# A graph network on one core: where segments that cross edge tiles are joined

**Trace summary.** One profiled execution on the slowest core, in us unless ns is written; L12 is line 12 of the kernel. 1 busy time (PEld: TensorE's weight loads), 2 busy tenths in 40 slices (PEclk: granted clock), 3 DMA queues, 4 the chain that ended last, 5 costly groups with the idle time before them and its releaser, 6 DMA issues. The chain is left out here.

```text
span 9628.1 us, 111163 instructions
## 1 busy us (share of the span) xinstructions
PE 5189.4 (54%) x30605; PEld 4726.4 (49%) x30605; DVE 4891.4 (51%) x9021; ACT 4055.0 (42%) x8645; POOL 4838.6 (50%) x5080
## 2 busy tenths in 40 slices
PE   2676665555555545555554555553555553555554
PEld 2666664455555435555543444443444442454453
DVE  5555555344444444444444444444555554555556
ACT  1555554444444334444432222223455443455553
POOL 4555553444444354444445555545555554555554
PEclk6666666777777667777766766766677776677776
DMA  2555553455555445555544555543444442444443
GB/s 73 148 147 147 147 147 102 122 174 172 175 173 174 138 144 174 175 175 175 175 123 138 158 158 157 160 135 86 117 121 128 120 121 76 117 121 122 122 121 97
DMA packets 1716456, 1337.17 MB, mean 139 GB/s; under 512 B 384532, under 2 KB 1558707, under 8 KB 1715844
## 3 DMA queue, kind: packets, MB, share of 16 engines
q1 hardware_dynamic: 1516020, 836.71, 29.7%
q0 software_dynamic: 199824, 493.36, 19.1%
HBM read 911.50 MB, written 417.86 MB: 138 GB/s over the span
## 5 line engine op out<-in xcount | busy, mean ns | idle before, releaser
L912 PE MATMUL bank<-s_msg,s_hot 128*128 128x144 f32 (+1 forms) x9408 | 2102.5, 383 | 2977.5 <-ACT s_part L797 2268.0
L739 POOL DMA_INDIRECT s_rows<-kv_tab,src_col x2346 | 2217.3, 945 | 2152.8 <-DVE s_msg L1062 1446.5
L912 PEld LDWEIGHTS bank<-s_msg,s_hot 128*128 128x128 f32 x9408 | 1763.7, 265 | 3101.1 <-ACT s_part L797 2331.4
L739 POOL DMA_INDIRECT s_rows<-xl_tab,src_col x1564 | 1504.4, 962 | 1268.9 <-DVE s_msg L1062 792.1
L887 PE MATMUL bank<-s_qwin,s_hot_t 128*128 128x128 f32 (+1 forms) x9408 | 1750.6, 345 | 148.8 <-ACT s_hot_t L760 107.6
L887 PEld LDWEIGHTS bank<-s_qwin,s_hot_t 128*128 128x128 f32 x9408 | 1706.2, 272 | 162.0 <-ACT s_hot_t L760 108.7
L797 ACT ACTIVATE s_part<-bank 128x288 f32<-128x288 f32 (+1 forms) x2352 | 893.5, 403 | 1828.3 <-PE bank L912 882.4
L760 ACT ACTIVATE s_hot_t<-bank 128x1024 f32<-128x1024 bf16 x588 | 598.9, 1019 | 2365.4 <-remote 2188.1
L971 DVE TENSOR_TENSOR_SCAN bank<-s_neg,bank 32x128 f32<-32x128 f32 (+1 forms) x588 | 245.9, 418 | 1792.9 <-PE bank L902 1111.4
L739 POOL DMA_INDIRECT s_rows<-gat_tab,src_col x782 | 739.8, 946 | 632.6 <-DVE s_msg L1062 403.4
L773 ACT ACTIVATE s_gap<-iota_free,rank_col 128x128 bf16<-128x128 f32 x3136 | 990.2, 388 | 47.2 <-PEq L1248 47.1
(11 more groups left out here) (291 smaller groups left out, 5364.7 us busy)
## 6 DMA issues: line engine op xcount, KB each, us to landing
s_qwin<-q_tab SPq DMA_DIRECT2D x3920, 64.0 KB
part_tab<-s_part SPq DMA_DIRECT2D x294, 576.0 KB
part_tab<-s_part SPq DMA_DIRECT2D x294, 544.0 KB
s_attr_t<-attr_tab SPq DMA_DIRECT2D x196, 512.0 KB
attr_tab<-s_attr_t SPq DMA_DIRECT2D x98, 512.0 KB
s_rows<-kv_tab,src_col POOLq DMA_INDIRECT x2346
s_rows<-xl_tab,src_col POOLq DMA_INDIRECT x1564
s_attr<-in_edge_attr SPq DMA_DIRECT2D x97, 256.0 KB
```

The lines of the kernel that those rows point to most:

```text
L739: pool.indirect_dma_start(out=rows[u][:, t, :], out_offset=None, in_=tab, in_offset=bass.IndirectOffsetOnAxis(ap=pl.src_col[:, i * G + t:i ...
L912: ins = pe.matmul(part_ps[c % 2][:, t * W:(t + 1) * W], hot[u][:, PAIR * c + t, :], msg[u % 2][:, PAIR * c + t, :], start=True, stop=True)
```

**Old kernel.**

| | before |
|---|---|
| median of three runs | 9664.81 us |
| profiled execution, its time | 9629.87 us |
| span of the profiled execution | 9628.1 us |
| PE busy | 5189.4 us (54%) |
| DVE busy | 4891.4 us (51%) |
| ACT busy | 4055.0 us (42%) |
| POOL busy | 4838.6 us (50%) |
| granted TensorE clock, mean | 0.69 |

**Reference program.**

```python
    scores = jnp.einsum('ehc,ehc->eh', q[col], k[row]) / np.sqrt(C)
    m = jax.ops.segment_max(scores, col, num_segments=n)
    ex = jnp.exp(scores - m[col])
    denom = jax.ops.segment_sum(ex, col, num_segments=n)
    w = ex / denom[col]
    out = jax.ops.segment_sum(v[row] * w[:, :, None], col, num_segments=n)
    out = out.reshape(n, H * C)
```

**Modification.** For the first five blocks of tiles the join runs inside the sweep, one block at a time: from 5 groups after a block's end, 13 steps of the pipeline each carry a small piece of it (on TensorE before the probabilities are turned, on VectorE between the messages and their maxima, on ScalarE at the end of its step). GpSimd gathers the block's last rows, SyncE loads and stores its first rows. The running values pass from block to block in three small tiles, and the node stage takes them over and joins the last two blocks in the old way, with all its tiles cut from 7 x 128 to 2 x 128 columns. The addition of the residual or bias to the whole stream, in three of the six node stages, moves from ahead of the join to behind its first transposes.

```diff
+MERGE_LAG = 5
+MERGE_STEPS = 13
...
+        self.EARLY = 0
+        while (self.EARLY + 1) * (P // G) + MERGE_LAG + MERGE_STEPS <= self.NG + 3:
+            self.EARLY += 1
+        self.LATE = self.TB - self.EARLY
...
+        def merging(n):
+
+            g, step = divmod(n - MERGE_LAG, P // G)
+            return (g - 1, step) if 1 <= g <= pl.EARLY and step < MERGE_STEPS else (0, -1)
+
...
+                    b, at = merging(n)
+                    rank0 = part_tab.rearrange("(t r) w -> t (r w)", r=P)[b * P:(b + 1) * P, :]
+                    if at == 0:
+                        wait_parts(sp, b + 1)
+                        wait(sp, firsts_stored, 16 * b)
+                        sp.dma_start(first[:, :], rank0[:, 0:W]).then_inc(firsts_loaded, 16)
+                    if at == MERGE_STEPS - 1:
+                        sp.wait_ge(firsts_joined, 2 * (b + 1))
+                        sp.dma_start(rank0[:, 0:D + H], first[:, 0:D + H]).then_inc(firsts_stored, 16)
...
+                    b, at = merging(g[3])
+                    if at == 0:
+                        wait_parts(pool, b + 1)
+                        wait(pool, keep_args, b)
+                        pool.indirect_dma_start(out=last[:, :], out_offset=None, in_=part_tab[0:(b + 1) * P * P, :],
+                                                in_offset=bass.IndirectOffsetOnAxis(ap=pl.tile_last_i[:, b:b + 1], axis=0)
+                                                ).then_inc(block_got, 16)
...
-                for u in range(S):
-                    pool.wait_ge(part_stored[u], 16 * len(range(u, done_blocks * (P // G), S)))
-                gather_last(pool, pl, part_tab, last_rows, last_got, 0, done_blocks)
+                wait_parts(pool, done_blocks)
+                gather_last(pool, pl, part_tab, last_rows, last_got, pl.EARLY, done_blocks)
...
+                    merge(*merging(n - 2))
+
+                def merge(b, at):
+                    if at == 4:
+                        act.wait_ge(keep_args, b + 1)
+                        act.activation(keep[:, :], keep[:, :], ACT.Exp, scale=scale).then_inc(keep_exps, 1)
+                        act.activation(take[:, :], take[:, :], ACT.Exp, scale=scale).then_inc(keep_exps, 1)
+                    if at == 8:
+                        act.wait_ge(join_args, b + 1)
+                        act.activation(f_own[:, :], f_own[:, :], ACT.Exp, scale=scale).then_inc(join_exps, 1)
+                        act.activation(f_run[:, :], f_run[:, :], ACT.Exp, scale=scale).then_inc(join_exps, 1)
...
+                def merge(b, at):
+                    if at == 2:
+                        pe.wait_ge(block_got, 16 * (b + 1))
+                        pe.transpose(turn_ps2[:, :], last[:, 0:D], pl.ident[:, :])
+                    if at == 3:
+                        pe.transpose(turn_ps2[0:H, :], last[:, D:D + H], pl.ident[:, :])
+                    if at == 4:
+                        pe.transpose(turn_ps2[0:H, :], last[:, D + H:W], pl.ident[:, :])
+                    if at == 6:
+                        pe.wait_ge(keep_exps, 2 * (b + 1))
+                        pe.matmul(turn_ps2[:, :], head[0:H, :], take[:, :], start=True, stop=True)
+                    if at == 7:
+                        pe.matmul(turn_ps2[:, :], head[0:H, :], keep[:, :], start=True, stop=True)
+                    if at == 8:
+                        pe.wait_ge(runs_ready, 2 * (b + 1))
+                        pe.transpose(turn_ps2[:, 0:H], pl.den_run[0:H, 0:P], pl.ident[0:H, 0:H])
+                        pe.transpose(turn_ps2[:, H:2 * H], pl.top_run[0:H, 0:P], pl.ident[0:H, 0:H])
+                    if at == 10:
+                        pe.transpose(turn_ps2[:, :], pl.num_run[:, 0:P], pl.ident[:, :])
+
                 def turn_probs(i, k, u, n):
                     wait(pe, exp_done, i + 1)
                     settle(pe, pe_passed)
+                    merge(*merging(n))
                     pe.transpose(max_ps, seg_max[:, :], pl.ident[0:R, 0:R])
...
+                def merge(b, at):
+                    pen = pl.whole_pen[0:H, b * P:(b + 1) * P]
+                    den_run, top_run = pl.den_run[0:H, :], pl.top_run[0:H, :]
+                    done = [16 * b + {2: 0, 3: 2, 4: 3, 6: 6, 8: 8, 10: 12}.get(at, 0)]
+
+                    def link(ins):
+                        done[0] += 1
+                        ins.then_inc(merge_step, 1)
+                        v.wait_ge(merge_step, done[0])
+
+                    if at == 2:
+                        for t, n_rows in ((pl.num_run, P), (pl.den_run, H), (pl.top_run, H)):
+                            if b == 0:
+                                ins = v.memset(t[0:n_rows, 0:1], 0.0)
+                            else:
+                                ins = v.tensor_copy(t[0:n_rows, 0:1], t[0:n_rows, P:P + 1])
+                        link(ins)
+                        link(v.tensor_copy(num[:, :], turn_ps2[:, :]))
+                    if at == 3:
+                        link(v.tensor_copy(den[:, :], turn_ps2[0:H, :]))
+                    if at == 4:
+                        top = turn_ps2[0:H, :]
+                        link(v.tensor_tensor_scan(top_run[:, 1:1 + P], pen, top, top_run[:, 0:1], ALU.add, ALU.max))
+                        link(v.tensor_tensor(keep[:, :], top_run[:, 0:P], pen, ALU.add))
+                        link(v.tensor_tensor(keep[:, :], keep[:, :], top_run[:, 1:1 + P], ALU.subtract))
+                        v.tensor_tensor(take[:, :], top, top_run[:, 1:1 + P], ALU.subtract).then_inc(keep_args, 1)
+                    if at == 6:
+                        v.wait_ge(keep_exps, 2 * (b + 1))
+                        link(v.tensor_tensor(num[:, :], turn_ps2[:, :], num[:, :], ALU.mult))
+                        link(v.tensor_tensor(den[:, :], den[:, :], take[:, :], ALU.mult))
+                        v.tensor_tensor_scan(den_run[:, 1:1 + P], keep[:, :], den[:, :], den_run[:, 0:1], ALU.mult, ALU.add
+                                             ).then_inc(runs_ready, 1)
+                    if at == 7:
+                        v.tensor_tensor_scan(pl.num_run[:, 1:1 + P], turn_ps2[:, :], num[:, :], pl.num_run[:, 0:1],
+                                             ALU.mult, ALU.add).then_inc(runs_ready, 1)
+                    if at == 8:
+                        v.wait_ge(firsts_loaded, 16 * (b + 1))
+                        link(v.tensor_tensor(m_run[:, :], turn_ps2[:, H:2 * H], bc(pl.goes_on_pen[:, b:b + 1], [P, H]), ALU.add))
+                        link(v.tensor_tensor(m_all[:, :], first[:, D + H:W], m_run[:, :], ALU.max))
+                        link(v.tensor_copy(den_in[:, :], turn_ps2[:, 0:H]))
+                        link(v.tensor_tensor(f_own[:, :], first[:, D + H:W], m_all[:, :], ALU.subtract))
+                        v.tensor_tensor(f_run[:, :], m_run[:, :], m_all[:, :], ALU.subtract).then_inc(join_args, 1)
+                    if at == 10:
+                        v.wait_ge(join_exps, 2 * (b + 1))
+                        x = first[:, 0:D].rearrange("p (h c) -> p h c", c=C)
+                        link(v.tensor_tensor(x, x, bc(f_own[:, :].unsqueeze(2), [P, H, C]), ALU.mult))
+                        link(v.tensor_tensor(den_in[:, :], den_in[:, :], f_run[:, :], ALU.mult))
+                        link(v.tensor_tensor(first[:, D:D + H], first[:, D:D + H], f_own[:, :], ALU.mult))
+                        link(v.tensor_tensor(carry[:, :].rearrange("p (h c) -> p h c", c=C),
+                                             turn_ps2[:, :].rearrange("p (h c) -> p h c", c=C),
+                                             bc(f_run[:, :].unsqueeze(2), [P, H, C]), ALU.mult))
+                        v.tensor_tensor(first[:, D:D + H], first[:, D:D + H], den_in[:, :], ALU.add).then_inc(firsts_joined, 1)
+                        v.tensor_tensor(first[:, 0:D], first[:, 0:D], carry[:, :], ALU.add).then_inc(firsts_joined, 1)
...
+                    merge(*merging(n))
                     v.tensor_tensor(out[:, :, D + H:W], max_ps.rearrange("p (t h) -> p t h", h=H),
...
-    NT = TB * P
+    E, L = pl.EARLY, pl.LATE
+    NT = L * P
...
-                    pe.wait_ge(last_got, 16 * TB * (merges + 1))
+                    pe.wait_ge(last_got, 16 * L * (merges + 1))
...
-                    for t in (num_run, den_run, top_run):
-                        ins = v.memset(t[:, 0:1], 0.0)
+                    for t, left, n_rows in ((num_run, pl.num_run, P), (den_run, pl.den_run, H), (top_run, pl.top_run, H)):
+                        ins = v.tensor_copy(t[:, 0:1], left[0:n_rows, P:P + 1])
                     link(ins)
-                    v.wait_ge(copied, 6)
-
-                    link(v.tensor_tensor_scan(top_run[:, 1:1 + NT], pl.whole_pen[0:H, :], top[:, :], 0.0, ALU.add, ALU.max))
-                    link(v.tensor_tensor(keep[:, :], top_run[:, 0:NT], pl.whole_pen[0:H, :], ALU.add))
+                    pen = pl.whole_pen[0:H, E * P:TB * P]
+                    v.wait_ge(turned_tiles, 1)
```

(87 more changed lines are left out.)

**Outcome.** New time over old: 1.0079, so slower.

The changed kernel takes 9735.95 us (median of ten runs, 9701.08 to 9761.66), the kernel before 9652.9 us in the same series; the ratio is 1.0079, with a 95% interval of 1.0057 to 1.0102. The change makes the kernel slower by 0.8%.

The account below looks back on a forecast made before the run. Node stages were taken to run nothing beside the join, and sweeps to hide part of the added work. The sum 9664.8 - 115 + 6 + 75 gave about 9631; predicted 9630 us, 8 in 10 between 9560 and 9705.

Parts of the forecast that it names:

- The node stages save 115 us, less 6 for the moved addition: Six node stages: chain of 34.4 us falls to some 15, saving about 19 each; moved addition costs 2 in three stages.
- VectorE has some two dozen operations, 6 us a join: Sweeps, VectorE: each join adds some two dozen small operations of 0.2 to 0.4 us, some 6 us over seven steps.
- VectorE's pieces delay the transpose of the scores, and hide in part in the gap of 0.37 to 2.35 us ahead of it: Sweeps: pieces delay the last message operation, partly hidden before the scores' transpose; with TensorE's, 2.5 us a join, 75 in all.
- TensorE's pieces, some 3 us a join, are partly hidden: Sweeps: ten small TensorE operations a join, some 3 us, ahead of the probabilities' transposes that VectorE waits for, partly hidden.
- The case named for the other side, 6 us a join and 9736 us: Sweep as tight ring hiding nothing: 180 us paid against 109 saved, about 9736 us; slower by over 0.5% given 0.17.
- a ring that hides nothing: Reason for the opposing case: the sweep is a tight ring, so each join costs 6 us.
- The range of 9560 to 9705 us: Whole kernel: the time was put between these bounds 8 times in 10, around 9630 us.

**Why the prediction was wrong.**

The main cause of the measured outcome: VectorE's pieces of the join stand ahead of the third and last message operation of a step, the one that lets GpSimd start its next eight gathers, and the step of the sweep is a ring through these gathers, with next to no slack. Each piece lengthens the ring by nearly its own length (in the first sweep 5.2 of 5.8 us a join). With the gathers released one operation earlier, and every piece left in place, the changed kernel took 9561.03 us instead of 9735.95, 0.8% less than the kernel before instead of 0.8% more.

- *The node stages save 115 us, less 6 for the moved addition.* Right. The chain from the first transposes to the first gather of node rows went from 34.4 to 16.6 us in the last stage, where 15 plus 2 for the addition had been put; all six stages became 121 us shorter in the traces, and with the node stages' half of the change alone the kernel took 9545.13 us, 102 us less than before.
- *VectorE has some two dozen operations, 6 us a join.* Right in size: 5.8 us in each of the six sweeps of the profiled execution.
- *VectorE's pieces delay the transpose of the scores, and hide in part in the gap of 0.37 to 2.35 us ahead of it; 2.5 us a join, 75 us in all.* This is the step that failed. The gap was measured from the last message operation to TensorE, which is not the engine that waits: in the kernel before, GpSimd's gathers waited for that operation 533 times (2666.4 us), TensorE 12 times (28.6 us). The joins in the sweeps cost 191 us (9735.95 against 9545.13 without them), 6.4 us each, two and a half times what was put; 169 us of it went when VectorE's pieces alone were left out. Who waited for the operation (L1062) in the kernel before:

```profile
who waited for it (us, times):
  POOL s_rows L739: 2666.4, 533
  PE bank L902: 28.6, 12
```

- *TensorE's pieces, some 3 us a join, are partly hidden.* They are nearly wholly hidden: with VectorE's pieces left out and TensorE's kept, the kernel took 9566.98 us, 22 us above the one without any join, and that includes GpSimd's gather of the last rows, for which the sum had no term (30 times 1.25 us).
- *The case named for the other side, 6 us a join and 9736 us.* It came in to the microsecond, and a time slower by over 0.5% had been given 0.17. The exact match is luck: the joins cost 191 us and not 180, the node stages gave 102 us and not 109, and the kernel before took 9652.9 us and not 9664.8, errors that nearly cancel. The reason given for the case, a ring that hides nothing, holds for the pieces of VectorE and not for those of TensorE. GpSimd's 533 waits were the evidence for it, so it should have been the likeliest case.
- The range of 9560 to 9705 us left it out for the same reason: its upper end allowed for some 5 us a join.

Left open: in the last three sweeps the loss in the two traces was larger and uneven (48, 48 and 80 us, where the first three had 41, 19 and 33). There steps of 10 to 12 us alternate with steps of 19 to 22 us; the kernel before has such pairs too, but fewer (31 steps of over 17.5 us in these sweeps, against 62). With the gathers released earlier the excess was nearly gone (these sweeps took 1309, 1373 and 1336 us, against 1354, 1403 and 1424, and 1306, 1355 and 1344 before, with 29 such steps). Part of it is not the joins' doing: with no join in any sweep they took 1315, 1375 and 1372 us in the profiled execution, 58 us more than before, with 47 such steps, while the first three sweeps were as long as before. Each count is of one execution; why a pair costs more than two even steps was not tried.

**What to carry to other kernels.**

Before work is put into the idle time of an engine, look up every waiter of the operation that comes next on that engine, with its count: an engine that is half idle in the page can still be the link on which another engine's long train of work hangs. Put such work behind the release, or let the waiter go at the last operation that it really needs; here one semaphore count decided between 0.8% slower and 0.8% faster. An eased wait that gains nothing by itself (in the kernel before the ratio was 1.0002, with an interval of 0.998 to 1.0023) can still be what makes the next change pay.

**What the runs showed of the hardware.**

GpSimd's gathers set a pace that their busy time does not tell. Each is recorded with 0.94 us, but the next starts 1.25 us later, so that eight take 10 us of a step of 14; the page shows GpSimd half idle. The Trainium skill, in "Perfetto Trace Analysis", section "GPSIMD Engine Instruction", advises to time GpSimd's instructions "by the start-to-start spacing of consecutive instructions" and not by the reported duration; this trace agrees, 1.25 against 0.94 us.

Not expected: in some stretches in which GpSimd issues gathers without a pause, a hand-over between two other engines comes late, though GpSimd is no part of it. One such stretch of the last sweep in the kernel before, TensorE's transpose of the scores:

```profile
8562.08 0.27 PE L902 MATMUL bank<-ident,s_alpha 128*64 128x128 f32 x1 [0.72 <-issue]
```

Its only direct reader on VectorE, alone:

```profile
8576.64 0.42 DVE L971 TENSOR_TENSOR_SCAN bank<-s_neg,bank 64x128 f32<-64x128 f32 x1 [14.66 <-DMA s_window_f<-row_tab]
```

The last two gathers of a train that had no pause, GpSimd alone:

```profile
8571.49 0.94 POOL L739 DMA_INDIRECT s_rows<-xl_tab,src_col  x1 [0.30 <-issue]
8572.73 0.94 POOL L739 DMA_INDIRECT s_rows<-xl_tab,src_col  x1 [0.30 <-issue]
```

And the eight loads of SyncE in that stretch, as one merged row:

```profile
8565.91 12.15 SPq L675 DMA_DIRECT2D s_qwin<-q_tab  x8
```

VectorE's scan starts 14.3 us after the recorded end of the transpose that it reads, and 3.9 us after the last gather started (the releaser named in its row is a transfer of the setup, long done); SyncE needs 12.15 us for its eight loads. In the steps of about 14 us the next messages likewise begin some 3 us after the last gather's start. Not every hand-over is late: in the first sweep of the changed kernel such a transpose, recorded from 651.60 us on for 0.41 us, was read by VectorE at 652.05, while gathers were started at 651.12 and 652.37. TensorE's ends are modelled in these records, and no run here changed the gathers themselves, so the cause of the late hand-over was not found; that the next step waits for the end of the gathers, which closes the ring, was seen in the rows only.
